# Two graph-attention layers on eight cores: the low half of P turned by DMA, and the heads' helper work moved

## The diff under test

Dense stage:

- P is no longer turned in float32. VectorE splits P, in two halves of 1024, into float16 `p_hi` (`split_high`) and `p_lo` (`split_low`); TensorE turns only `p_hi`, as float16; `p_lo` is turned by a DMA transpose from the SP queue (`turn_low`), two of 128x1024 per tile, into a ring of three. `low_pT` is gone. `make_pv` is cut into `make_pv_high` (the two products with the high part) and `make_pv_low` (the product with the low part, in two halves of 8 blocks, at the end of the iteration). P has one float32 buffer in place of two; the second holds `p_hi` and `p_lo`.
- `leaky` and `leaky_maximum` go from VectorE to ScalarE, as Prelu in place; the exponential is made in two halves.
- The first y is made once the first block of x^T is split; the order of the first instructions on ScalarE and VectorE changes with it.
- x is loaded in four quarters. `scale_w` moves up to right behind `row_maximum(1)`, and two of its instructions go to ScalarE (`extended_w`) and one to iteration 1 (`low_extended_w`).
- s of the first 8 tiles is turned at the head of iteration 9, stored and spread in that iteration; the near masks stand at other places; three near cuts more are made before the heads.

Heads:

- `high_part` for heads 1 to 3 is a DMA with a cast from float32 to float16, issued by GpSimd.
- Steps 5 and 10 (far halves) and 27 (whole) are made by VectorE (`own_step`).
- v of head 0 is weighed straight into float16 for its first three tiles, and `sum_first` runs their high part before the low part is there.
- weighing, low parts, mixing and adding stand at other masks; the last half has three groups, of 3, 3 and 2 row tiles, and the last two row tiles are normalised on VectorE.

The core of the diff:

```diff
 def sync_program(sp):
+            def turn_low(t, half):
+                n = 2 * t + half
+                sp.wait_ge(p_lo_full, n + 1)
+                if n >= LOW_RING:
+                    sp.wait_ge(pv_made, n - LOW_RING + 1)
+                sp.dma_start_transpose(pT_lo[:, n % LOW_RING], p_lo[:, half * N // 2:(half + 1) * N // 2]
+                                       ).then_inc(pT_lo_full[half], 16)
+            for t in range(NT - 1):
+                if t == S_PART_AT[0]:
+                    store_s(0)
+                load_turned_edges(2 * t + 2)
+                if t == S_PART_AT[0]:
+                    spread_s(0)
+                if t + 3 < NT:
+                    for half in range(2):
+                        load_edges(t + 3, half)
+                turn_low(t + 1, 0)
+                if t < NT - 2:
+                    load_turned_edges(2 * t + 3)
+                turn_low(t + 1, 1)
+                if t < 3:
+                    load_x(t + 1)
 def tensor_program(pe):
-                    ins = nc.tensor.transpose(pT_ps[:, c % 2, m * P:(m + 1) * P], probs[:, t % 2, j * P:(j + 1) * P], ident[:])
+                    ins = nc.tensor.transpose(pT16_ps[:, c % 2, m * P:(m + 1) * P], p_hi[:, j * P:(j + 1) * P], ident16[:])
+            def make_pv_low(t, half):
+                pe.wait_ge(pT_lo_full[half], 16 * (t + 1))
 def scalar_program(act):
+            def leaky(t, half):
+                nc.scalar.activation(p_f32[:, cols], p_f32[:, cols], ACT.Prelu, alpha=ALPHA).then_inc(leaky_full, 1)
 def vector_program(dve):
-                leaky(t + 1, 0)
-                leaky_maximum(t + 1)
-                low_pT(t, 2)
+                if t == 0:
+                    scale_w()
+            def split_high(t, half):
+                nc.vector.tensor_copy(p_hi[:, cols], p_f32[:, cols]).then_inc(p_hi_full, 1)
+            def split_low(t, half):
+                nc.vector.tensor_tensor(p_lo[:, cols], p_f32[:, cols], p_hi[:, cols], ALU.subtract).then_inc(p_lo_full, 1)
+                split_high(t + 1, 0)
+                split_low(t + 1, 0)
+                if t == NT - 2:
+                    invert(t)
+                split_high(t + 1, 1)
+                split_low(t + 1, 1)
 # heads
-        GROUPS = (slice(0, 2), slice(2, 4), slice(4, 6), slice(6, 7), slice(7, 8))
+        GROUPS = (slice(0, 3), slice(3, 6), slice(6, 8))
+        OWN_STEPS = (5, 10, 27)
-        TAKEN_AT = (13, 22, 31, 41, 48, 56)
+        TAKEN_AT = (13, 30, 35, 44, 51, 58)
+        MIXED_AT = (15, 33, 42, 50, 57)
+        GROWN_AT = (19, 36, 45, 53, 60)
+        ADDED_AT = (31, 39, 48, 55, 62)
-        WEIGHED_AT, HIGH_AT, LOW_AT = (31, 39), (33, 42), (34, 44)
+        WEIGHED_AT, LOW_AT = (3, 32, 47), (17, 38, 52)
+            def own_step(n, cols):
+                nc.vector.tensor_scalar(masks[:, slot(n), 0, cols], s_all[:, h % 2, cols], minus_d[:, h, j:j + 1], 2.0,
+                                        ALU.is_ge, ALU.mult, saturate=False).then_inc(own_step_full, 1)
+            def high_part(h):
+                pool.wait_ge(values_full, 3 + h)
+                nc.gpsimd.dma_start(v[:, h % 2, 0], values[:]).then_inc(v_hi_landed, 16)
```

More of the change, by code:

```diff
@@ L239, in spread_s @@
             def spread_s(part):
                 first, last = S_PARTS[part]
-                into = st.s_near[:] if part == 0 else probs[:, (NT - 2) % 2, first * P:last * P]
-                sp.wait_ge(s_part_full, part + 1)
-                sp.dma_start(s_first[first:last, :], st.s_rows[0:last - first, :]).then_inc(s_part_stored, 16)
+                into = st.s_near[:] if part == 0 else p_f32[:, first * P:last * P]
                 sp.wait_ge(s_part_stored, 16 * (part + 1))
                 if part == 1:
-                    sp.wait_ge(pT_turned, NB * (NT - 1))
+                    sp.wait_ge(p_lo_full, 2 * NT)
@@ L260, in sync_program, with load_x @@
-            load_turned_edges(NT - 1, 0)
+            def load_x(quarter):
+                tiles = slice(quarter * NT // 4, (quarter + 1) * NT // 4)
+                sp.dma_start(x_all[:, tiles], x[tiles.start * P:tiles.stop * P].rearrange("(t p) c -> p t c", p=P)
+                             ).then_inc(x_loaded[quarter], 16)
+            load_turned_edges(0)
+            load_turned_edges(1)
+            for half in range(2):
+                load_edges(1, half)
+            load_x(0)
+            for half in range(2):
+                load_edges(2, half)
@@ L579, in scalar_program @@
+            exponentials(0, 1)
             high_h3(7)
-            for t in range(NT):
-                more = t + 1 < NT
-                if more:
-                    if t > 0:
-                        relu(t - 1)
-                    high_pT(t, 0)
-                else:
-                    high_pT(t, 0)
+            for t in range(NT - 1):
+                if t > 0:
                     relu(t - 1)
-                if more:
-                    linked(2 * t)
+                if t == S_PART_AT[0]:
+                    copy_s_part(0)
+                high_pT(t, 0)
+                linked(2 * t)
@@ L591, in scalar_program @@
                 high_pT(t, 1)
-                if not more:
-                    linked(2 * NT - 3)
-                if t in S_PART_AT:
-                    copy_s_part(S_PART_AT.index(t))
-                if t in NEAR_STEPS and more:
+                leaky(t + 1, 0)
+                if t == S_PART_AT[1]:
+                    copy_s_part(1)
+                if t in NEAR_STEPS:
                     near_steps(t, 0)
                 high_pT(t, 2)
-                if not more:
-                    near_steps(t, 0)
@@ L622, in scalar_program @@
-            linked(2 * NT - 1)
+                if t in NEAR_STEPS:
+                    near_steps(t, 1)
+            high_pT(NT - 1, 0)
+            relu(NT - 2)
+            high_pT(NT - 1, 1)
+            linked(2 * NT - 3)
+            high_pT(NT - 1, 2)
+            near_steps(NT - 1, 0)
+            high_pT(NT - 1, 3)
+            high_x1T(NT - 2)
+            act.wait_ge(edges_turned, 1)
+            nc.scalar.activation(edge_turned_sb[:], e_ps[0:NT, 1, 0:P], ACT.Copy, saturate=False
+                                 ).then_inc(edge_turned_full, 1)
@@ L819, in vector_program @@
             low_h3(6)
+            for half in range(2):
+                split_high(0, half)
+                split_low(0, half)
             for t in range(NT - 1):
@@ L1083, in sum_tile @@
                     weights = masks[:, slot(n), m, t * P:(t + 1) * P]
-                    for l in range(2):
-                        ins = nc.tensor.matmul(into, weights, v[:, h % 2, j, m, l], start=(first and unit == m == l == 0),
+                    for l in parts:
+                        ins = nc.tensor.matmul(into, weights, v[:, h % 2, l, j, m], start=(first and unit == m == l == 0),
                                                stop=True, skip_group_check=True)
@@ L1362, in early_moments @@
             def early_moments(tiles):
-                dve.wait_ge(added_full, 2 * LAST)
+                dve.wait_ge(added_full, 2 * LAST - 1 + tiles.start // HALF)
                 for t in range(tiles.start, tiles.stop):
```

481 lines of the change are left out of this document (267 added, 214 removed).

## The computation

```python
# layer 0
h1, h2, h3 = x @ W1, x @ W2, x @ W3
e = leaky_relu(h1 @ h2.T, 0.2)                 # N x N
attention = softmax(where(adj > 0, e, -1e12))
x = layernorm(x + relu(attention @ h3))
# layer 1, 4 heads of 64 channels
q = (x @ W).reshape(N, 4, 64)
s, d = q @ a[:64], q @ a[64:]                  # one number per node and head
e[i, j] = leaky_relu(s[i] + d[j], 0.2) per head
attention = softmax(where(adj > 0, e, -9e15))
x = layernorm(x + elu(attention @ q))
```

## Where the time went without the edit

| | us |
|---|---|
| median of 3 runs (lowest, highest) | 418.12 (417.66, 418.95) |
| the profiled execution | 417.22 |
| its span on the slowest core, core 2 (mean granted TensorE clock 0.989) | 415.4 |
| spans of the eight cores | 408.6 to 415.4 |

### Its profile

How to read it: one execution, slowest core, us unless ns; L and a number is a source line. 1 busy time by engine, 2 the same in 40 slices (tenths; PEclk the granted TensorE clock), 3 DMA queues, 4 the chain that set the end, 5 groups by cost and what they waited for, 6 DMA issues and landing times.

```text
span 415.4 us, 14055 instructions; the slowest of 8 cores (408.6 to 415.4 us)
## 1 busy us (share of the span) xinstructions
PE 390.7 (94%) x6189; PEld 328.3 (79%) x6189; DVE 341.8 (82%) x835; ACT 276.7 (67%) x318; POOL 31.8 (8%) x49
## 2 busy tenths in 40 slices
PE   8899989999999999979999989899897999999991
PEld 8756667678667776756787679899897999999991
DVE  2499698778887887758888878999988999978985
ACT  2525454655465646547776668799999999999153
POOL 0300000100110011001001111000000000000021
PEclk9999999999999999999999999899999999999997
DMA  7779556345643563474536312302002000000024
GB/s 193 219 171 301 130 159 204 72 147 189 200 126 90 194 204 82 173 200 105 164 140 204 105 35 75 106 5 105 5 3 89 18 5 3 6 3 5 3 68 141
DMA packets 16968, 46.17 MB, mean 111 GB/s; under 512 B 1597, under 2 KB 6922, under 8 KB 16522
## 3 DMA queue, kind: packets, MB, share of 16 engines
q1 hardware_dynamic: 16906, 45.27, 36.4%
HBM read 43.12 MB, written 2.14 MB: 109 GB/s over the span
## 4 chain that ended last, share of the span: by engine, by line
PE 40%; ACT 28%; DVE 14%; issue 9%; DMA 6%; POOL 1%; SPq 1%; POOLq 0%; DVEq 0%; ACTq 0%
ACT masks L1166 23%; PE e_ps L353 14%; PE out_ps L403 6%; PE out_ps L405 5%; PE out_ps L404 5%; PE pT_ps L388 5%; DMA probs<-xT 3%; PE x_ps L425 2%; DMA s_near<-s_first 2%; PE y_ps L336 2%; DVE probs L676 1%; ACT v L1196 1%; DVE pT_lo L709 1%; ACT grown L1202 1%; DVE masks L1267 1%
## 5 line engine op out<-in xcount | busy, mean ns | idle before, releaser
L1085 PE MATMUL acc<-v,masks 128*128 128x65 f16 x4096 | 136.4, 194 | 4.8 <-DVE masks L1269 3.4
L1085 PEld LDWEIGHTS acc<-v,masks 128*128 128x128 fp8e4 x4096 | 135.4, 98 | 5.8 <-DVE masks L1269 4.1
L1166 ACT ACTIVATE masks<-probs,d_huge 128x2048 fp8e4<-128x2048 f32 (+1 forms) x64 | 108.5, 1773 | 0.0
L531 ACT ACTIVATE pT_hi<-pT_ps 128x512 f16<-128x512 f32 x64 | 38.2, 597 | 69.9 <-PE pT_ps L388 69.7
L403 PE MATMUL out_ps<-h_hi,pT_hi 128*128 128x257 f16 x256 | 70.6, 276 | 5.0 <-DVE pT_lo L709 5.0
L405 PE MATMUL out_ps<-h_hi,pT_lo 128*128 128x257 f16 x256 | 69.9, 273 | 0.0
L404 PE MATMUL out_ps<-h_lo,pT_hi 128*128 128x256 f16 x256 | 69.5, 271 | 0.0
L676 DVE CUSTOM_DVE_ANT_0 probs<-e_ps,edge_bias 128x512 f32<-128x512 f32 x64 | 43.6, 683 | 12.7 <-PE e_ps L353 12.7
L709 DVE TENSOR_TENSOR pT_lo<-pT_ps,pT_hi 128x512 f16<-128x512 f32 x64 | 43.8, 685 | 9.9 <-ACT pT_hi L531 9.9
L1267 DVE SCALAR_TENSOR_TENSOR masks<-masks,adjT 128x512 int32<-128x512 int32 (+1 forms) x80 | 46.2, 578 | 6.9 <-ACT masks L1166 6.9
L353 PE MATMUL e_ps<-xT_hi,y_hi 128*128 128x512 f16 x128 | 48.5, 379 | 0.8 <-DVE bankmax L676 0.8
(11 more groups left out here) (146 smaller groups left out, 499.3 us busy)
## 6 DMA issues: line engine op xcount, KB each, us to landing
adj_in<-adj SPq DMA_DIRECT2D x32, 512.0 KB, 7.9
adjT_in<-adj_turned SPq DMA_DIRECT2D x32, 512.0 KB, 6.0
probs<-s_rows SPq DMA_DIRECT2D x3, 1024.0 KB, 5.3
probs<-xT SPq DMA_DIRECT2D x4, 512.0 KB, 11.1
x_all<-x SPq DMA_DIRECT2D x1, 2048.0 KB, 21.1
out<-x_all SPq DMA_DIRECT2D x16, 128.0 KB, 1.9
q<-w SPq DMA_DIRECT2D x2, 256.0 KB, 8.6
s_near<-s_first SPq DMA_DIRECT2D x1, 512.0 KB, 7.2
```

The costliest lines, as they stand in the source:

```text
L1085: ins = nc.tensor.matmul(into, weights, v[:, h % 2, j, m, l], start=(first and unit == m == l == 0), stop=True, skip_group_check=True)
L1166: nc.scalar.activation(masks[:, slot(NT * h + j), 0, cols], s_row, ACT.Relu, bias=d_huge[:, h, j:j + 1], scale=HUGE, saturate=False).then_ ...
```

## On the chip

The edit saved 4.8% of the run time.

The changed kernel takes 397.37 us (median of four, 397.01 to 400.41) where the kernel before takes 417.94 (four, 417.66 to 418.95): a ratio of 0.952, 95% interval 0.947 to 0.957. The forecast was 397. The seven others need 391.4 to 394.4.

The account below looks back on a forecast made before the run. TensorE was taken to bound the dense stage, ScalarE the heads. Terms -12.3 - 2.7 - 1.5 + 1.2 - 4.5 - 1.1 = -20.9 on 417.2 gave 396.3, about 397.2 for the median, said as 397; range 389 to 412.

Parts of the forecast that it names:

- Part 1: Dense stage: float16 transposes on TensorE save 0.77 us per tile, 12.3 us over 16 tiles; lower bound nothing.
- The upper bound, 13.6: Dense stage: most that Part 1 could save, in us, if float16 transposes go by columns like the score matmuls.
- The cover: Dense stage: the work moved to VectorE and ScalarE fits beside TensorE's new pace; 0.4 us in six iterations at worst.
- Part 2: Dense stage: two 256 KB DMA transposes per tile stay hidden, with some 10 us for each transfer.
- Rival A: Dense stage: DMA transposes fill the DMA engines, from 2.9 us of engine time each; 463 us at 5.1; chance 0.12.
- Rival B: Dense stage: DMA transposes land late behind edge loads, 1 us in each of 15 iterations, 412 us; chance 0.12.
- Part 3: Dense stage: store and spread of s_near two iterations earlier remove the longer pair's 2.75 us; 2.7 taken.
- Part 4: Start: first scores about 1 us forward, x in quarters, scale_w waiting for GpSimd; -1.5 us, between -5 and +3.
- Part 5: Last tile and passage to the heads: late second half of p_lo and moved steps cost +1.2 us together.
- Parts 6 and 7: Heads: relief of ScalarE gives -4.5 us (-2 to -5.9); end: smaller last group gives -1.1 (-1.6 to +1).
- The range: Whole kernel: 389 to 412 us, leaving out A and part of B; terms at their ends gave 389 and 405.
- Rival E: Dense stage on ScalarE: Prelu and exponential share no function table, two loads of 1.28 us per tile, 413 us; chance 0.04.

Follow-up runs that it names:

- e4: Changed kernel with each of the 256 TensorE transposes of P's high part issued twice; 406.44 us, ratio 0.9814.
- e3: Changed kernel with each 128x1024 DMA transpose followed by another of 128x512 into a buffer nobody reads; 402.83 us, ratio 0.972.
- e11: Changed kernel with store and broadcast of `s_near` issued by GpSimd and each 1 MB heads' broadcast in quarters; 401.82 us, ratio 0.9641.
- e12: Kernel of e11 with the near masks' steps half an iteration later; 398.43 us, ratio 0.9596.
- e10: Changed kernel with x loaded by one DMA of 2 MB, not four of 512 KB; 399.51 us, ratio 0.9596.
- e1: Kernel before with only the values' high and low parts put in two separate blocks; 415.48 us beside 415.23, ratio 1.0007.
- e6: Changed kernel with the old order of the values, low part right behind high part; 406.83 us, ratio 0.9784.
- e5: Changed kernel once more, unchanged, as reference of its session and second profile; 397.64 us, ratio 0.9559.
- e2: Changed kernel without its 32 DMA transposes, low-part products made with constant weights; 399.26 us, ratio 0.963.

## Afterwards

### Why the prediction was right, and where it was wrong

- **Part 1, the transposes: right for the inner tiles, over-counted at the ends.** 0.76 us per tile on core 2 from iteration 2 to 9 ((97.61 - 92.28) / 7) against 0.77. But "with 16 tiles 12.3" took TensorE as the path everywhere; by e4 it is in 12 or 13. (The upper bound, 13.6, adds up to 13.8 from its own figures.) The cover held: no wait of TensorE for ScalarE or VectorE in those iterations. `split_high` cost 0.91 and not 0.685 and the exponential's halves 1.15 and not 1.13; neither mattered.
- **Part 2, the DMA transposes: right that they hide, with a margin smaller than I had it.** 1.7 to 1.8 us of engine time each lie between my 0.9 and the limit of 2.9. The two figures of the Trainium skill that I set beside each other bracket this as well: eight blocks of 1309 ns ("VectorE: DVE Perf Modes", The three transpose paths) would be 10.5 us, and even the whole way to landing took only 4.9; 261 GB/s ("DMA: Bandwidth & Descriptors", Latency and other measured facts) would be 1.0 us, and the engines were held about 1.8. Rival A did not come, not even with half a load more (e3), where single cores got later at the tenth tile but the pace stayed. Rival B came almost at one tile only, iteration 10, on two of eight cores in either profile (2.62 and 0.54 us; 1.24 and 0.51), and once for 0.45 us in iteration 8.
- **Part 3, s_near: over-counted, in two ways.** The 2.75 us were read on core 2. By the median iteration 10 took 15.5 where 14.5 is the pace of one with y, so only 1.0 was to be had, and it came: 13.7 is 1.8 less, of which 0.8 is the transposes. On core 2 itself "what is late next is nothing that I can name" was the missing step: iteration 10 still took 16.76 (17.14), now waiting for a DMA transpose. That it was the load moved forward that met the transposes is not shown; with the load on another queue (e11, e12) they were late as well.
- **Part 4, the start: wrong.** -1.5 was forecast, nothing came (60.0 to 60.1 or 60.5); core 2's -1.4 is no evidence, since before its iteration 1 was a long one. I had the scale holding VectorE until 48.9. It came at 38.9 on core 2 and held nothing there, and on other cores held VectorE for up to 3.3 us; e10 shows that the saving by the quarters, 3.3 us by the median, is real. But the first scores did not come 1 us forward (20.3 before, 20.8 and 20.2 after), and iteration 0 starts at 31.7 or 31.1 where it started at 29.8: TensorE waits 1.61 for `low_h3` before it, where it waited 0 to 0.6. Iterations 0 and 1 together are 1.2 shorter by the median, through waits for masks and for P that went on five of the cores; on the three that had none before they are as long as they were.
- **Part 5, the passage: wrong in the good direction.** -0.3 was forecast with the two tiles' transposes, -2.4 came by the median, though by e4 only a third of that saving counts there. No transpose was late at tile 15. Which of the moved steps gave the rest no run tells apart.
- **Parts 6 and 7, the heads and the tail: right sum on core 2 (-5.7 against -5.6), wrong reasoning.** "That is the most that can come back; the sums can't be shorter than about 135" took 31.4 ns per matmul as fixed; they took 131.9 to 134.7 on the seven other cores, since the values' order, which I had passed over as an addressing detail, made it 29.8. And the tail did not shorten by 1.1: by the median it is 9.2 and 9.6 us where it was 8.5, for TensorE runs ahead of VectorE. Sums and tail together gave -8.1, of which the order alone gives nothing (e1) and the relief of ScalarE alone nothing or up to 3 us (e6). VectorE as what is late next was foreseen, and it is: 14.9 of 15.
- **The range.** The terms at their unfavourable ends (start +4.5, passage +3, heads +2.5, end +2.1) add up to 409 and not to the 405 that stands there, and the transposes' lower bound of nothing is another 12; the measured time does not depend on it.
- **Rival E** did not come. The profile has one ACT_TABLE_LOAD, at the start, none in the loop; Prelu and the exponential alternate without one. The rule of the Trainium skill ("ScalarE: Activation LUTs", Table sets: the hidden batching unit) that a switch of sets costs a load is not put to a test here, as no switch happens.

So that 397.4 was measured where 397 was forecast is in good part luck: start and inner iterations fell short by 5.3 to 5.8 us, passage, sums and tail gave some 4.6 more.

### What to carry over

When a change speeds one engine, mark where that engine is the path before multiplying by the number of tiles: the first and the last iterations of a pipeline have other masters. When the cores differ, read the price of a delay on all of them: the slowest core's 2.75 us were 1.0 by the median. Two edits that relieve two engines of similar load may each be worth little and together 8 us, so test them in pairs, and watch what else the edit that takes one back changes. A diff that only reorders an array is also a change to the engine that reads it.

### What was not expected of the hardware

- Two successive 128x65 matmuls with the same mask as weights take 29.8 ns each when their moving operands lie 4160 B apart in a partition, and 31.4 when they lie 130 B apart (503 against 477 in 15 us without a gap; e1 and e6 show it in both directions). Why was not tried.
- In the heads TensorE stands still for 0.3 to 2.4 us at a time, marked issue, and where it does so for long the granted clock behind it is lower (0.89 from 270 to 285 us on core 2); with the three transfers of 1 MB into all partitions cut to 64 KB most of this goes (1.7 to 0.5 us per core), though one of 1.6 stayed. That its instructions are fetched late is the likely reason, argued and not shown.
- The partition reduction on GpSimd, one small instruction, was followed by its successor after 6.9 to 9.2 us where x came in quarters of 512 KB (16 cores of two profiles) and after 11.3 to 15.2 where it came as 2 MB (e10, eight cores).
- A DMA with a cast from GpSimd's queue, 520 KB, landed after 5.7 us and after 10.4 when it wrote pieces of 130 B: 12336 packets in place of 432 (e5, e6).
- A DMA transpose of 128x1024 two-byte elements holds the DMA engines for 1.7 to 1.8 us. The plain loads of e2 move 11.31 MB in 57.1% of 73 us, so 256 KB in 1.0 us; I had taken 0.9.
